# AdaLN block with resonance attention and a top-2 expert layer: layer norm moved into the projection's weights, another order of transfers and small pieces

**Trace summary.** How to read it: one execution, slowest core, us unless ns; L and a number is a source line. 1 busy time by engine, 2 the same in 40 slices (tenths; PEclk the granted TensorE clock), 3 DMA queues, 4 the chain that set the end, 5 groups by cost and what they waited for, 6 DMA issues and landing times.

```text
span 323.0 us, 6095 instructions
## 1 busy us (share of the span) xinstructions
PE 261.4 (81%) x1714; PEld 151.5 (47%) x1714; DVE 190.6 (59%) x650; ACT 178.8 (55%) x294; POOL 136.4 (42%) x179
## 2 busy tenths in 40 slices
PE   3698649997898963998984989978899999999700
PEld 1364214332433320433321332237898999999700
DVE  7879542878679680479431625528884545555336
ACT  2263534897685970587793666944354555555300
POOL 6212611373236146054857311743377744444500
PEclk9999896999998987799795887999999999999955
DMA  4300264413351005340125430112222432201164
GB/s 114 100 1 0 64 160 104 115 51 100 92 147 40 11 1 139 98 103 24 55 72 141 106 100 0 60 45 60 77 85 87 116 84 68 70 34 35 42 243 156
DMA packets 25688, 25.81 MB, mean 80 GB/s; under 512 B 6152, under 2 KB 18504, under 8 KB 25656
## 3 DMA queue, kind: packets, MB, share of 16 engines
q1 hardware_dynamic: 21416, 19.62, 22.8%
q0 software_dynamic: 2272, 4.72, 4.4%
q10 hardware_dynamic: 1968, 1.07, 1.1%
HBM read 10.75 MB, written 6.78 MB: 54 GB/s over the span
## 4 chain that ended last, share of the span: by engine, by line
PE 44%; DVE 19%; POOL 10%; SPq 9%; issue 9%; DMA 6%; ACT 2%; POOLq 0%; DVEq 0%; ACTq 0%
PE AV L1392 7%; PE S L1537 7%; PE S L1379 4%; SPq L440 4%; SPq L441 3%; POOL xrows L605 3%; PE AV L1524 3%; PE R L1342 3%; PE S L1505 3%; PE R L1524 2%; DMA KA<-qkT 2%; PE S L1510 2%; PE S L1507 2%; PE S L1509 2%; PE S L1506 2%
## 5 line engine op out<-in xcount | busy, mean ns | idle before, releaser
L767 ACT ACTIVATE tanh<-S 128x1024 f32<-128x1024 f32 x128 | 121.4, 1043 | 48.4 <-PE S L1379 48.2
L1392 PE MATMUL AV<-tanh,gvz 128*32 128x512 f32 x512 | 79.4, 671 | 0.0
L679 POOL DMA_INDIRECT yrows<-proj,qkT x39 | 37.3, 957 | 35.1 <-DVE proj L1302 31.6
L1379 PE MATMUL S<-QA,KA 32*128 32x512 f32 x256 | 38.2, 542 | 16.8 <-DMA KA<-qkT 14.6
L1379 PEld LDWEIGHTS S<-QA,KA 32*128 32x128 f32 x256 | 14.5, 198 | 79.0 <-ACT tanh L767 33.0
L788 ACT ACTIVATE sg<-S 128x344 f32<-128x344 f32 x39 | 17.8, 458 | 42.5 <-PE S L1510 42.5
L1293 DVE SCALAR_TENSOR_TENSOR hid<-sg,qkT,S 128x344 f32<-128x344 f32 x39 | 22.3, 572 | 29.9 <-ACT sg L788 29.6
L605 POOL DMA_INDIRECT xrows<-h2x,addr x32 | 31.2, 975 | 18.7 <-DVE h2x L1069 9.2
L532 POOL TENSOR_TENSOR rstd<-ve,mhalf 128x4 f32<-128x4 f32 x12 | 12.6, 1046 | 61.5 <-DVE ve L858 61.5
L1537 PE MATMUL S<-wd,hidT 128*128 (+1 forms) x234 | 32.7, 276 | 0.0
L1537 PEld LDWEIGHTS S<-wd,hidT 128*128 128x128 f32 (+1 forms) x234 | 29.2, 191 | 0.2 <-issue 0.2
(11 more groups left out here) (230 smaller groups left out, 483.6 us busy)
## 6 DMA issues: line engine op xcount, KB each, us to landing
QA<-qkT SPq DMA_DIRECT2D x60, 64.0 KB, 2.1
KA<-qkT SPq DMA_DIRECT2D x60, 64.0 KB, 2.1
qkT<-xrows SPq DMA_DIRECT2D x39, 66.0 KB, 1.9
wraw<-in_L_ffn_Wg SPq DMA_DIRECT2D x8, 172.0 KB, 2.6
wraw<-in_L_ffn_Wu SPq DMA_DIRECT2D x8, 172.0 KB, 2.3
xin<-in_L_attn_x SPq DMA_DIRECT2D x4, 256.0 KB, 3.1
wd<-in_L_ffn_Wd SPq DMA_DIRECT2D x8, 128.0 KB
room<-yrows SPq DMA_DIRECT2D x4, 256.0 KB, 4.5
```

The source lines that it names most:

```text
L679: pool.indirect_dma_start(yrows, bass.IndirectOffsetOnAxis(ap=xg.bitcast(I32)[:, j % XRING, D:D + 1], axis=0), yv[:, j % YRING], None).the ...
L767: a.activation(tanh[:, n % 4], S[:, n % SPAIRS], ACT.Tanh, bias=-THRESHOLD * SHARPNESS, scale=SHARPNESS).then_inc(tanh_ready, 1)
L1379: last = mm(S[:, n % SPAIRS, u], KA[r0:r0 + 32, i, kt * P:(kt + 1) * P], QA[r0:r0 + 32, i, :], start=True, stop=True)
L1392: last = mm(AV[32 * lane:32 * lane + 32, :], gvz[:, kt, i, lane], tanh[:, n % 4, lane % 2], start=s == 0, stop=s == STEPS - 1)
```

**Starting point.**

| what | value |
|---|---|
| time, median of 3 | 324.92 us (323.87 to 325.25) |
| the profiled execution: time, span | 324.71 us, 323.0 us |
| busy: PE, DVE, ACT, POOL | 261.4, 190.6, 178.8, 136.4 us |
| first projection of batch 0, first scores | 15.84, 30.86 us |
| first scores of batches 1, 2, 3 | 79.84, 128.06, 173.52 us |
| last score matmul starts; first tile of tokens gathered and turned | 210.47; 215.22 us |
| expert layers; sums and stores | to 305; 305 to 323 us |

**Reference program.**

```python
h = _layernorm(x, axis=-1) * (1 + ca) + sa            # ca, sa, ga, ... from silu(c) @ wmod
# attention on h:
x_norm = _layernorm(h, gamma, beta)                   # a second layer norm
q = (x_norm @ w_q) ; k = (x_norm @ w_k) ; v = (h @ w_v)      # 16 heads of 8
q = _l2_normalize(q) ; k = _l2_normalize(k)
align = jnp.einsum('bhqd,bhkd->bhqk', q, k)
resonance = 0.5 + 0.5 * jnp.tanh((align - COLLAPSE_THRESHOLD) * SHARPNESS)
gate_q = 0.25 + 0.75 * jax.nn.sigmoid(jnp.einsum('bhtd,d->bht', q, g_q))
gate_k = 0.25 + 0.75 * jax.nn.sigmoid(jnp.einsum('bhtd,d->bht', k, g_k))
modulation = resonance * gate_q[..., :, None] * gate_k[..., None, :]
fused = jnp.einsum('bhqk,bhkd->bhqd', modulation, v)
x = x + ga * (fused @ w_o + b_o)
h = _layernorm(x, axis=-1) * (1 + cb) + sb
x = x + gb * ffn(h)           # 8 experts of width 344, the best 2 of each token, weighted
```

**Patch.**

- The second layer norm has no pass of its own. Its mean and gamma are put into the projection's weights once (`center` times the scaled weights), beta becomes a `bias` row block, and the projection reads `hT` alone. VectorE multiplies the result by `rstdh` and adds `bias` as it copies it out of PSUM. The tile `hn`, its transposes (piece "hn") and the copy `xnT` are gone.
- The sync queue stores the pads after the expansions of batch 0, and issues quads 0 to 2 of each later batch ahead of the third weight load.
- ScalarE copies the gate (GQT) out of PSUM; GpSimd multiplies for the gate columns at the start and scales q and k in two halves.
- The pieces stand at other steps, the engines' lists are reordered, and the warm-up matmuls number 4 and 16 where they were 6 and 20. The spare banks used ahead of the first batch are 5, formerly 3.

```diff
-    HEAT_START = (6, 20, 8, 4)
+    HEAT_START = (4, 16, 8, 4)
-    H_STEP, HN_STEP, H1_STEP, HN1_STEP = 13, 15, 0, 1
+    H_STEP, H1_STEP = 14, 1
-    LOGIT_STEPS = (0, 8, 8, 6)
-    RANK_STEPS = (0, 12, 12, 8)
+    LOGIT_STEPS = (0, 11, 11, 7)
+    RANK_STEPS = (0, 15, 13, 9)
...
-            sp.wait_ge(pads_ready, 1)
-            sp.dma_start(xrows[E * CAP:E * CAP + UNUSED * P]..., pads[:, 0:UNUSED])
             sp.dma_start(bo[:], b_o.partition_broadcast(P)).then_inc(s_bo, 16)
...
             load_weights(1)
             for i in range(1, QUADS):
                 expand(0, i)
+            sp.wait_ge(pads_ready, 1)
+            sp.dma_start(xrows[E * CAP:E * CAP + UNUSED * P]..., pads[:, 0:UNUSED])
             for b in range(B - 1):
                 n = NW // B * b
-                for m in (2, 3, 4):
-                    load_weights(n + m)
-                for i in range(QUADS):
+                load_weights(n + 2)
+                load_weights(n + 3)
+                for i in range(QUADS - 1):
                     expand(b + 1, i)
+                load_weights(n + 4)
+                expand(b + 1, QUADS - 1)
                 load_weights(n + 5)
...
+            residual(2)
+            store_rows(1, range(TOP))
             weights(10)
-            store_rows(1, range(TOP))
...
+                    if s == GATE_STEPS[b]:
+                        r = full("gate", b)
+                        if b >= 1:
+                            act.wait_ge(fused_ready, b)
+                        a.activation(GQT[:], r[:], ACT.Copy).then_inc(ring_free_act, 1)
...
             def prep_qkv(b, tt):
+                dve.wait_ge(rstd_ready, 2 * b + 2)
...
-                v.tensor_copy(proj[:, tt], r[:, 0:PROJ]).then_inc(ring_free, 1)
+                last = v.scalar_tensor_tensor(proj[:, tt, 0:QKG], r[:, 0:QKG], rstdh[:, tt:tt + 1], bias[:],
+                                              ALU.mult, ALU.add)
+                if b == 0:
+                    last.then_inc(qk_ready, 1)
+                else:
+                    v.tensor_copy(proj[:, tt, QKG:PROJ], r[:, QKG:PROJ]).then_inc(ring_free, 1)
...
-            weights(n)
             post_center(B - 2)
             post_norm(B - 2)
             post_h2(B - 2)
+            weights(n)
             weights(n + 1)
-            prep_gqt(B - 1)
             post_logit(B - 2)
...
-                pe.wait_ge(*freed("hn", b))
-                mm(r[:, 0:2 * D + NG], xnT[:, tt], wproj[:, 0:2 * D + NG], start=True, stop=True)
-                mm(r[:, 2 * D + NG:PROJ], hT[:, tt], wvp, start=True, stop=True).then_inc(ring_full, 1)
+                pe.wait_ge(*freed("h", b))
+                mm(r[:, 0:PROJ], hT[:, tt], wproj[:], start=True, stop=True).then_inc(ring_full, 1)
+
+            def fold_weights():
+
+                pe.wait_ge(betas_ready, 1)
+                pe.wait_ge(wgate_ready, 1)
+                mm(claim("bias")[:, 0:QKG], betas[:], wproj[:, 0:QKG], start=True, stop=True).then_inc(ring_full, 1)
+                pe.wait_ge(center_ready, 1)
+                pe.wait_ge(wscaled_ready, 1)
+                mm(claim("weight")[:, 0:QKG], center[:], wscaled, start=True, stop=True).then_inc(ring_full, 1)
```

More of the change, by code:

```diff
@@ L103, in adaln_block @@
         wv = sb("wv", [P, D])
+        bias = sb("bias", [P, QKG])
+        center = sb("center", [P, P])
+        betas = sb("betas", [P, P])
         spread = sb("spread", [32, 4, P], F32R)
@@ L133, in adaln_block @@
         rstd = sb("rstd", [P, TT])
+        rstdh = sb("rstdh", [P, TT])
         room = sb("room", [P, 4, TT * D])
-        hh, hn, hT, xnT = (room[:, n].rearrange("p (t d) -> p t d", t=TT) for n in range(4))
+        hh, hT = (room[:, n].rearrange("p (t d) -> p t d", t=TT) for n in (0, 2))
         qkT = sb("qkT", [P, 2, 2, TT * P], F32R)
@@ L232, in adaln_block @@
         h_ready = sem("h_ready")
-        hn_ready = sem("hn_ready")
-        xT_ready = sem("xT_ready")
-        qkv_ready = sem("qkv_ready")
+        s_affine = sem("s_affine")
+        center_ready = sem("center_ready")
+        betas_ready = sem("betas_ready")
+        products_ready = sem("products_ready")
+        wscaled_ready = sem("wscaled_ready")
+        qk_ready = sem("qk_ready")
         sq_ready = sem("sq_ready")
@@ L322, in by_scalar @@
         def by_scalar(key):
-            return key[0] == "q" or key[0:2] == ("qkv", 0) or (key[0] == "mod" and key[1:] != (0, 0))
+            return key[0] in ("q", "gate", "mod", "bias", "weight") or key in (("h", 0), *(("qkv", 0, tt) for tt in range(TT)))
         def freed(*key):
@@ L333, in adaln_block @@
             if n == MODS_FIRST - 1:
+                use("bias")
+                use("weight")
                 use("h", 0)
-                use("hn", 0)
                 for tt in range(TT):
@@ L352, in pieces @@
                 yield "h", 1
-            if b == 0 and s == HN1_STEP:
-                yield "hn", 1
-            if b >= 1 and s == PROJ_STEP:
+            if b >= 1 and s == PROJ_STEPS[b]:
                 yield "wo", b - 1
@@ L366, in pieces @@
                 yield ("qT", "kT")[TURN_STEPS[b].index(s)], b + 1
+            if b + 2 < B and s == H_STEP:
+                yield "h", b + 2
             if b >= 1 and s == RANK_STEPS[b]:
                 yield "rank", b - 1
[L369 to L372, removed]
         for b in range(B):
@@ L383, in adaln_block @@
         LAST = len(order) - 4
+        SPARE = (R[:], *(S[:, n, u] for n in (SPAIRS - 1, SPAIRS - 2) for u in range(2)))
         def bank_number(n):
-            return 1 if n >= LAST else n % 3 if n < FIRST else 0
+            return 1 if n >= LAST else n % len(SPARE) if n < FIRST else 0
         def ring_bank(*key):
-            return (R[:], S[:, SPAIRS - 1, 0], S[:, SPAIRS - 1, 1])[bank_number(USE[key])]
+            return SPARE[bank_number(USE[key])]
         def use_before(*key):
@@ L406, in _ @@
             sp.dma_start(wv[:], w_v).then_inc(s_wqkv, 16)
+            with nc.allow_non_contiguous_dma(reason="small column loads"):
+                sp.dma_start(gam[:], gamma.rearrange("(d a) -> d a", a=1)).then_inc(s_affine, 16)
+                sp.dma_start(bet[:], beta.rearrange("(d a) -> d a", a=1)).then_inc(s_affine, 16)
+            for b in range(1, B):
+                sp.dma_start(xin[:, b], xs[:, b]).then_inc(s_x[b], 16)
             for lane in range(LANES):
@@ L412, in _ @@
                     sp.dma_start(wo[r0:r0 + HD, :], src[i]).then_inc(s_wo, 16)
-            for b in range(1, B):
-                sp.dma_start(xin[:, b], xs[:, b]).then_inc(s_x[b], 16)
-            sp.wait_ge(pads_ready, 1)
-            sp.dma_start(xrows[E * CAP:E * CAP + UNUSED * P].rearrange("(i p) c -> p i c", p=P), pads[:, 0:UNUSED]
-                         ).then_inc(unused_stored, 16)
             sp.dma_start(bo[:], b_o.partition_broadcast(P)).then_inc(s_bo, 16)
@@ L541, in norm, with gate_products @@
             def norm(b, which):
-                power(rstd[:], ve[:], var_ready, 2 * b + which + 1).then_inc(rstd_ready, 1)
+                power((rstd, rstdh)[which][:], ve[:], var_ready, 2 * b + which + 1).then_inc(rstd_ready, 1)
+            def gate_products():
+                pool.wait_ge(s_gates, 32)
+                g.tensor_tensor(sq[:, 0].rearrange("p (a h d) -> p a h d", a=2, h=HEADS),
+                                wqk.rearrange("p (a h d) -> p a h d", a=2, h=HEADS),
+                                gqk[:].unsqueeze(2).to_broadcast([P, 2, HEADS, HD]), ALU.mult).then_inc(products_ready, 1)
             def squares(b, half):
@@ L555, in unit_qk @@
                 pool.wait_ge(rn_ready, b + 1)
-                q = proj[:, :, 0:2 * D].rearrange("p t (g d) -> p t g d", d=HD)
-                g.tensor_tensor(q, q, yr[:].rearrange("p (t g) -> p t g", t=TT).unsqueeze(3).to_broadcast(
-                    [P, TT, NG, HD]), ALU.mult).then_inc(qn_ready, 1)
+                rn = yr[:].rearrange("p (t g) -> p t g", t=TT)
+                for a in range(2):
+                    q = proj[:, :, a * D:(a + 1) * D].rearrange("p t (g d) -> p t g d", d=HD)
+                    g.tensor_tensor(q, q, rn[:, :, a * HEADS:(a + 1) * HEADS].unsqueeze(3).to_broadcast(
+                        [P, TT, HEADS, HD]), ALU.mult).then_inc(qn_ready, 1)
             def gated(b):
@@ L609, in norm2 @@
                 power(rstd2[:], ve2[:], var2_ready, b + 1).then_inc(rstd2_ready, 1)
+            pool.wait_ge(s_wqkv, 48)
+            gate_products()
             norm(0, 0)
+            value_columns()
             norm(0, 1)
             norm(1, 0)
+            gated(0)
             norm(1, 1)
-            gated(0)
             g.memset(hid[:], 0.0)
@@ L628, in _ @@
             gated(1)
-            weights(2)
             norm(2, 0)
@@ L633, in _ @@
             residual(0)
+            weights(2)
             weights(3)
+            squares(2, 0)
             norm2(0)
-            squares(2, 0)
             squares(2, 1)
@@ L734, in copy_mods @@
```

(151 more changed lines are left out.)

72 lines of the change are left out of this document (26 added, 46 removed).

**Forecast.** The prediction took TensorE to bound the attention stage; 14.6 us of waits, 6 us of slow matmuls and 2 to 3 us at the start made about 23 us, less a fifth 18 us: 307 us, range 299 to 316.

**Outcome.** The edit saved 10.3% of the run time.

The changed kernel takes 291.79 us (median of 4, 290.6 to 293.47) against 325.09 us before (323.87 to 327.92): ratio 0.8968, 95% interval 0.8892 to 0.9045, or 33 us less.

A forecast was written before the change was run, and what follows sets the result against it.

The forecast's parts named there:

- The three waits for KA: Attention stage, batch 0 and starts of batches 2 and 3: TensorE's waits for late KA transfers all go, 14.6 us.
- The slow matmuls behind a stop: After each KA stop eight value matmuls take 1.94 us, against 1.06 later: about 2 us a stop, 6 in all.
- The norm in the later batches: In the batches after batch 0, the folded norm shrinks the pieces by under 1 us each.
- The start: Batch 0: the folded norm removes hn's transposes and a copy but adds copies on ScalarE; 2 to 3 us gained.
- The discount: A fifth off about 23 us, as steps will sometimes wait for a projection, a logit or the last rows' store.
- The way to a slower kernel: Later logits and ranks delay row stores and weight splits, so experts start later: about 328 us (slower: chance 0.03).

**Why the prediction was wrong.**

The prediction was 307 us with a range from 299 to 316; the kernel took 291.79 us against 325.09. The direction and the main cause were right, the sum was 15 us short.

The main cause of the outcome is the order of the sync engine's queue, the transfers of the spread q and k ahead of the pads' store and of the third weight load. With this order alone in the kernel before, the time was 303.65 us against 325.71 (ratio 0.9237), which is 22 to 25 of the 33 us.

The sum, term by term. From the first scores to the first expert matmul the changed kernel is 31.8 us shorter: 14.6 us of waits for KA are gone, the other idle time is shorter by about 1 us, and TensorE is busy for about 16 us less. The prediction had 14.6 us, 5 us of new waits, and 6 us less for slow matmuls, with nothing in the sum for the smaller pieces. Its two misses, 10 us in the busy time and 6 us in the new waits, make up the 15 us within a microsecond.

The three waits for KA. The prediction counted 14.6 us of idle TensorE in three waits for the late transfers and expected all to go. They went, in the changed kernel and with the queue's order alone. Right.

The slow matmuls behind a stop. It put 2 us on each stop, 6 us in all, since eight value matmuls took 1.94 us behind one and 1.06 us elsewhere. With the waits that gives 20.6 us for the queue, and the run with the queue alone saved 22 to 25 us, about 8 of them busy time of the stage: about right for those three stops. But it applied this cost to them alone. In the changed kernel the same 768 score and value matmuls take 107.2 us where they took 117.6, with a mean granted clock of 0.97 in the stage instead of 0.88; with the queue alone they take 113.1. With the norm's pass out of batches 1 to 3 as well they still take 113.0: the last 6 us came only with the rest of the change. The 1.94 us and the 1.06 us are the two levels of the clock, 1.2 and 2.4 GHz: the granted clock was 0.50 while eight took 1.94 us (51.07 to 53.01 us before the change) and 1.00 while eight took 1.06 (58.76 to 59.82). By the mean granted clocks TensorE spent an estimated 45 us of this stage at the low level before, 20 with the queue alone and 9 after the change. This is in line with the Trainium skill, "TensorE: Matmul & The Clock Gate", section "What's actually happening": a clock gate that follows how busy the array has been passes half of the pulses when it was idle. The trace before the change agrees at the waits for KA, behind which the clock was 0.50.

The norm in the later batches. "In later batches the pieces shrink by under 1 us each" is the step that failed first. It priced the transposes of hn (0.66 us) and not the waits for them. Before the change TensorE stood 3.3 us for hn in the attention stage and 3.2 us until the copy of the transposed h had freed the bank for hn's transposes, and behind the two longest of these stops (2.44 and 3.16 us) eight value matmuls took 1.94 and 1.44 us. With the norm's pass taken out of batches 1 to 3, on top of the queue's order, the kernel took 298.08 us, 3.5 us less by the ratios, whose intervals overlap a little, and 5.6 by the medians; in a second pair with later logits the same step was worth 7.5 us (309.68 to 302.18). Putting such a pass back into the changed kernel cost 20 us (311.34 us), since its list of pieces leaves no room for it. The projection, by contrast, did not get cheaper by being one matmul and not two: a step that holds one lasts 2.32 us before (86.21 to 88.53 us) and 2.31 after (33.16 to 35.47), both have 416 columns.

The start. It forecast 2 to 3 us for the shorter chain of batch 0; the projection begins at 13.87 us and not at 15.84, the first scores come at 28.68 us and not at 30.86. Right, with 2.2 us.

The discount. "I take off a fifth, because the pieces' chains through VectorE and GpSimd do not get faster" is the second step that failed. 5 us came off for waits that would replace the old ones. With the queue alone half of that was real: all idle time but the waits for KA grew from 17.5 to about 20.0 us, the gaps where a warm-up matmul's record is missing left out. In the changed kernel it is about 16.5 us. New waits did come, above all 3.0 us for h2x (the normalized rows for the experts), 2.4 for the projections' bank and 1.9 for the turned q, but 6.5 us for hn and its bank and 3.2 us for the router's h2T went. One stop for h2T, 1.57 us of idle time, cost 3.4 us with the slow steps behind it. About 6 us lie between the kernel with the queue's order and no later norm (298.08 us) and the changed one. Their traces put them in the start (2.2 us, without 1.6 us of low clock in the one execution), batch 0 (1.4 us) and batch 1 (3.5 us), where the stop for h2T is gone. The new places of the logits alone do not bring this: moved three steps later by themselves, with the ranks two steps later, they cost 6.0 and 4.1 us. What those two runs lacked is, among others, GpSimd's new order, which puts the eight row stores of batch 1 ahead of a weight split: in the changed kernel they begin at 141.01 us, with the later logits and ranks they began at 151.88 us, behind the split and 2.36 us of idle time. No run has that order alone. How much of the 6 us each reordering carries, and what the copy of the gate on ScalarE does, stays open.

The way to a slower kernel. The prediction named later logits and ranks that put off the row stores and the weight splits. The mechanism is real and was met twice, though both times it cost TensorE its time in the attention stage. With the queue's old order put back into the changed kernel (and GpSimd's tenth weight split ahead of the row stores, as before), TensorE waited 41.2 us for KA, around the third wait because a late weight split held up the transfers, and the kernel took 337.19 us, slower than before. With the later logits and ranks, the eight row stores delayed the next norm's power on GpSimd and TensorE stopped for 7.5 us. In the changed kernel the first cannot happen, because the transfers no longer stand behind the splits, and of the second 3.0 us are left. The two parts are thus not a sum: the queue's order is worth 22 to 25 us on the old lists and, with the place of that one split, 45 us on the new ones (337.19 to 291.79).

**What to carry to other kernels.**

Where several engines run fixed lists, sum every wait of the bounding engine in the stage, small ones too, before pricing a reordering; here what lay behind the three large ones gave, with the shorter start, a quarter to a third of the gain. Count the slow matmuls behind the small waits too: of the 31.8 us by which the attention stage got shorter, about 16 were busy time. A queue that issues in order should hold nothing that waits for another engine in front of what the bounding engine needs next: once it doesn't, the other engine may be late without cost, and pieces can be placed more freely. Do not subtract a flat share for new waits; look in the lists for the engine that would bring them.

**What the runs showed of the hardware.**

A stop of TensorE can cost more than its idle time even if it is short: with the queue's new order in the kernel before, 1.57 us idle made two steps 3.4 us longer, with eight value matmuls at 1.93 and 1.94 us, then back at 1.06. Not every stop does. The longest in the attention stage of the changed kernel, 3.02 us, has no slow matmuls behind it (timeline of PE: start, us, instruction, in brackets the idle time before it and its releaser):

```profile
155.22 0.66 PE L1358 MATMUL R<-ident,h2x 128*128 128x128 f32 x4 [3.02 <-DVE h2x L1050]
155.80 1.07 PE L1426 MATMUL AV<-tanh,gvz 128*32 128x512 f32 x8
```

So the price of one stop cannot be read from its length here; the sum over a stage can. With four waits for KA of 7.5 to 11.8 us (41.2 us in all) the changed kernel took 45.4 us more than without them.

The sync queue takes 0.6 us to issue each transfer of q or k, so that a quad of eight needs 5 us before its last one has even left, and this transfer lands 2.1 us later. A weight load that waits for a semaphore holds up all that stands behind it in the queue. The Trainium skill says so in "DMA: Bandwidth & Descriptors", section "Anatomy of one DMA — SWDGE (gpsimd) path": a wait for a semaphore is made by the issuing sequencer ahead of the dispatch. The trace agrees for the sync engine's queue, which issued at 121.50 us in the kernel before, right after the load at 121.06 us that had waited for GpSimd.
